# Reordering two splits between matmul stages and copying the router scores to SBUF in a Perceiver block

## The diff under test

Three edits. GpSimd makes the low halves of the four value parts of w_qkv before it clears v_bd, and no longer waits for the split of the projection before adding the bias rows. ScalarE and VectorE split the projection matrix behind the four key tiles (and on VectorE behind the last value tile). VectorE copies the transposed scores from PSUM to the SBUF tile score_T, and the searches read that tile.

```diff
@@ gpsimd
+            weights_low(range(4))
             pool.wait_ge(v_ps, B * NS)
             pool.memset(v_bd[:], 0.0).then_inc(vbd_zero, 1)
             pool.wait_ge(vbd_zero, 1)
...
             pool.wait_ge(vbd_zero, 3)
-            weights_low(range(12))
+            weights_low(range(4, 12))
             pool.wait_ge(rows_in, 32)
-            pool.wait_ge(proj_split, 2)
             add_row_bias(1, bout_rows)
@@ scalar
             values_out(6)
+            for n in range(4):
+                heads_high(n, kl_halves, n)
+                qkv_high((8 + n,))
             act.wait_ge(proj_in, 64)
             for i in range(2):
                 act.activation(proj_hi[:, :, i, :], proj_twice[:], ACT.Identity,
                                scale=head_mask[:, i:i + 1]).then_inc(proj_hi_done, 1)
-            for n in range(4):
-                heads_high(n, kl_halves, n)
-                qkv_high((8 + n,))
             values_out(7)
@@ vector
             values_out(6)
+            for n in range(4):
+                heads_low(n, kl_halves, n)
+            values_out(7)
             for i in range(2):
                 dve.wait_ge(proj_hi_done, i + 1)
                 dve.scalar_tensor_tensor(out=proj_lo[:, :, i, :], in0=proj_twice[:], scalar=head_mask[:, i:i + 1],
                                          in1=proj_hi[:, :, i, :].bitcast(F32), op0=ALU.mult,
                                          op1=ALU.subtract).then_inc(proj_split, 1)
-            for n in range(4):
-                heads_low(n, kl_halves, n)
-            values_out(7)
@@ vector, router
             dve.wait_ge(scoreT_ps, 1)
-            scores = ps[0:E, 7, :]
+            link(dve.tensor_copy(score_T, ps[0:E, 7, :]))
             for b in range(B):
-                ins = dve.max(top_w[:, b, :], scores[:, L * b:L * (b + 1)])
+                ins = dve.max(top_w[:, b, :], score_T[:, L * b:L * (b + 1)])
             link(ins)
             for b in range(B):
-                ins = dve.max_index(top_i[:, b, :], top_w[:, b, :], scores[:, L * b:L * (b + 1)])
+                ins = dve.max_index(top_i[:, b, :], top_w[:, b, :], score_T[:, L * b:L * (b + 1)])
             link(ins)
```

## The program it belongs to

```python
# x 8x64x512, ctx 8x512x512, 16 heads of 32, FEAT 128, 16 experts, capacity 8
x = x + cross_attention(layernorm(x), ctx, ctx)         # softmax attention, biases
def linear_attention(x):                                # elu1(t) = t + 1 if t > 0 else exp(t)
    q, k, v = heads(x @ w_qkv)
    q = elu1(einsum('bhnd,hdf->bhnf', q, proj_matrix))
    k = elu1(einsum('bhnd,hdf->bhnf', k, proj_matrix))
    kv = einsum('bhnf,bhnd->bhfd', k, v)
    z = 1 / (einsum('bhnf,bhf->bhn', q, k.sum(axis=2)) + 1e-8)
    return (einsum('bhnf,bhfd->bhnd', q, kv) * z) @ w_out + b_out
x = x + linear_attention(layernorm(x))
def experts(x):                                         # each expert picks 8 tokens per batch row
    scores = softmax(x @ gate_w.T).transpose(0, 2, 1)
    top_w, top_idx = top_k(scores, 8)
    h = gelu(x[top_idx] @ Wg.T) * (x[top_idx] @ Wu.T)
    out = scatter_add(zeros, top_idx, (h @ Wd.T) * top_w)
    return out + (gelu(x @ Ws_g.T) * (x @ Ws_u.T)) @ Ws_d.T
x = x + experts(layernorm(x))
```

## Baseline

| | |
|---|---|
| median of three runs | 668.29 us (668.26 to 669.16) |
| profiled execution: its time, its span | 669.16 us, 667.4 us |
| TensorE busy (matmul) | 638.6 us, 96% |
| VectorE busy | 313.8 us, 47% |
| ScalarE busy | 254.5 us, 38% |
| GpSimd busy | 34.8 us, 5% |
| granted TensorE clock, mean | 0.997 |
| chain that ended last | PE 76%, DMA 9%, DVE 8%, ACT 4%, issue 2%, SPq 1% |

### One profiled run, no edit

How to read it: one execution, slowest core, us unless ns; L and a number is a source line. 1 busy time by engine, 2 the same in 40 slices (tenths; PEclk the granted TensorE clock), 3 DMA queues, 4 the chain that set the end, 5 groups by cost and what they waited for, 6 DMA issues and landing times.

```text
span 667.4 us, 10401 instructions
## 1 busy us (share of the span) xinstructions
PE 638.6 (96%) x4216; PEld 415.3 (62%) x4216; DVE 313.8 (47%) x645; ACT 254.5 (38%) x486; POOL 34.8 (5%) x38
## 2 busy tenths in 40 slices
PE   6989999999999999999999988999999999998997
PEld 5758777777878786678978565444443444443433
DVE  4965636344553615754778774423323232313123
ACT  5645536454544535546684342112121221111210
POOL 0300000000000001535000000000000000000000
PEclk9999999999999999999999998999999999999999
DMA  8211010110340000031229714999999999999961
GB/s 298 97 63 64 2 65 0 65 36 29 110 207 0 2 1 2 1 111 29 101 108 398 302 77 175 376 362 392 390 416 410 410 402 400 391 376 398 365 263 69
DMA packets 14347, 129.55 MB, mean 194 GB/s; under 512 B 2720, under 2 KB 2848, under 8 KB 6240
## 3 DMA queue, kind: packets, MB, share of 16 engines
q1 hardware_dynamic: 12576, 127.15, 49.0%
q10 hardware_dynamic: 1728, 1.77, 0.8%
HBM read 125.90 MB, written 1.05 MB: 190 GB/s over the span
## 4 chain that ended last, share of the span: by engine, by line
PE 76%; DMA 9%; DVE 8%; ACT 4%; issue 2%; SPq 1%; DVEq 0%; ACTq 0%
PE ps L1211 23%; PE ps L1495 14%; DMA w_u<-in_wu 8%; PE ps L1532 7%; PE ps L1405 5%; PE ps L1505 4%; PE ps L1281 4%; PE ps L1354 3%; PE ps L1545 3%; PE ps L1257 3%; PE ps L1292 2%; PE ps L1322 2%; PE ps L1444 2%; PE ps L1456 1%; DMA v_s<-in_wv 1%
## 5 line engine op out<-in xcount | busy, mean ns | idle before, releaser
L1495 PE MATMUL ps<-w_u,x_slot 128*64 128x512 f32 x256 | 58.1, 595 | 2.7 <-DMA w_u<-in_wu 2.7
L1495 PE MATMUL ps<-w_g,x_slot 128*64 128x512 f32 x256 | 58.1, 595 | 1.4 <-ACT x_slot L779 0.8
L1532 PE MATMUL ps<-w_d,hid_T 128*64 128x512 f32 x256 | 58.1, 596 | 0.7 <-issue 0.7
L582 ACT ACTIVATE probs<-ps,neg_max 128x512 f32<-128x512 f32 x64 | 43.5, 688 | 39.1 <-DVE neg_max L898 39.1
L741 ACT ACTIVATE hid<-ps 128x512 f32<-128x512 f32 x24 | 14.4, 598 | 102.6 <-PE ps L1495 76.8
L1211 PE MATMUL ps<-wv_hi,ctx_hi 128*128 128x512 f32 x128 | 51.6, 403 | 0.7 <-ACT v_s L563 0.7
L1211 PE MATMUL ps<-wv_lo,ctx_hi 128*128 128x512 f32 x128 | 50.0, 390 | 0.0
L878 DVE COPY probs_T<-ps 128x512 f32<-128x512 f32 x28 | 19.4, 692 | 64.9 <-PE ps L1281 64.9
L1211 PE MATMUL ps<-wv_hi,ctx_lo 128*128 128x512 f32 x128 | 49.8, 389 | 0.0
L898 DVE TENSOR_REDUCE neg_max<-ps 128x1 f32<-128x512 f32 x64 | 39.7, 682 | 18.4 <-PE ps L1257 18.3
L1073 DVE TENSOR_TENSOR hid<-hid,ps 128x512 f32<-128x512 f32 x24 | 16.5, 687 | 66.5 <-PE ps L1495 36.9
(11 more groups left out here) (247 smaller groups left out, 1187.3 us busy)
## 6 DMA issues: line engine op xcount, KB each, us to landing
w_u<-in_wu SPq DMA_DIRECT2D x16, 2048.0 KB, 17.0
w_d<-in_wd SPq DMA_DIRECT2D x16, 2048.0 KB, 13.4
w_g<-in_wg SPq DMA_DIRECT2D x16, 2048.0 KB, 14.3
ctx_raw<-in_ctx SPq DMA_DIRECT2D x7, 1024.0 KB, 4.8
w_qkv<-in_wqkv SPq DMA_DIRECT2D x1, 3072.0 KB, 15.1
ws_g<-in_wsg SPq DMA_DIRECT2D x1, 2048.0 KB, 8.0
ws_u<-in_wsu SPq DMA_DIRECT2D x1, 2048.0 KB, 7.8
ws_d<-in_wsd SPq DMA_DIRECT2D x1, 2048.0 KB, 21.2
```

The costliest lines, as they stand in the source:

```text
L582: act.activation(probs[:, p, :], bank(SCORE[p]), ACT.Exp, bias=neg_max[:, p:p + 1], scale=1.0, accum_out=row_sum[:, p:p + 1]).then_inc(exp ...
L1495: ins = pe.matmul(ps[64 * fh:64 * (fh + 1), dst, :], x_slot[:, e, dt, :], weights[e % 2][:, dt, BANK * fh:BANK * (fh + 1)], start=(dt == 0 ...
L1532: ins = pe.matmul(ps[64 * fh:64 * (fh + 1), 6 + side(n), :], hid_T[:, side(n), j, 64 * fh:64 * (fh + 1)], w_d[e % 2][:, KT * fh + j, :], s ...
```

## A guess before measuring

The prediction took TensorE, busy for 96% of the span, to bound the kernel. Its terms summed as 668.3 - 0.3 + 0.4 + 0.6 = 669.0 us, within 667.6 to 670.4 us.

## Measured

Run time went up by 1.1%.

The changed kernel took 674.85 us (four runs, 672.86 to 676.87) beside 668.27 us for the kernel before: ratio 1.0107, interval 1.0067 to 1.0147. Timed again later, it took 673.17 us beside 667.13 us: ratio 1.0103, interval 1.0077 to 1.0129. It is slower by about 6 to 7 us.

The account below looks back on a forecast made before the run.

Parts of the forecast that it names:

- First step: Value weights' low halves ahead of the v_bd clearing: most of 1.7 us of VectorE delay goes; 0.3 us off.
- 0.21 us of visible idle time: TensorE's only visible idle time up to the last residual, taken to mean it hardly waits for VectorE's chain; 0.3 us off.
- Second step: Projection split behind the key tiles: at its old 2.48 us it ends at 311.65 us, TensorE waits 0.6; 0.4 us on.
- strongest other outcome: GpSimd's bias additions stretch the moved split by 1.7 us: kernel 670.5 us; slower by over 0.2% had chance 0.28.
- 0.27 us wait for k_feat: TensorE's wait just after the projection split, claimed to give back some of the 0.6 us wait.
- had long been met: GpSimd's removed wait for the projection split, claimed to have been long met at 308.85 us; no time counted.
- Third step: Score copy out of PSUM: 0.69 us fully on the path, sixteen searches perhaps slightly shorter; 0.6 us on, net.
- Fourth step: Expert stage starts when routing ends, its weight loads wait for buffers TensorE frees: it should pass the shift on.

## Review

### Why the prediction was wrong

I forecast 669.0 us, within 667.6 to 670.4 us, and no change as the likeliest. It was about 1% slower. The main cause is that two of the three moves put a VectorE instruction on the path beside a GpSimd stretch that held it off: a normalisation beside the clearing of v_bd (5.03 us instead of 1.47, TensorE's work 2.8 us later) and the low half of the projection matrices beside the bias additions (4.24 us instead of 2.48, TensorE's work 2.4 us later). Together these two cost all but 0.04 of the 0.99% that the edits cost when made alone. No run had both overlaps removed from the changed kernel at once.

**First step: "most of this 1.7 us goes", and 0.3 us off.** The 1.7 us are what GpSimd's subtractions of the value weights cost VectorE in the kernel before: 0.92 us on the first tile's normalisation (1.47 instead of 0.55) and 0.77 us on the small product ahead of it (0.93 instead of 0.16; the forecast gives 0.77 as its length). With the subtractions made ahead of the clearing of v_bd this was to shrink. The step failed, in sign and size. The forecast took the subtractions away from under the first tile's normalisation and did not ask what GpSimd would do there instead: the 5.2 us clearing of v_bd. The normalisation took 5.03 us (before: 1.47), ending 0.27 us behind the clearing. With GpSimd's new order alone the kernel was 0.42% slower (669.74 us beside 667.29). With the same order and the clearing held back until three tiles were normalised, the normalisation took 0.55 us and the kernel 667.22 us beside 667.32. That shows the overlap as the cause of the 2.8 us. It also shows the hoped-for 0.3 us to be nothing: TensorE's stretch from the first to the last residual of the cross attention is 17.92 us without a hold-up of the first three tiles and 17.91 us with the old one. TensorE has other work queued there.

The 0.21 us of visible idle time, from which the step argued, says what a faster VectorE can give. It does not say what a slower one can take: that depends on how long the work ahead in TensorE's own order lasts. It lasted for the old hold-up of 1.7 us and not for the new one of 4.5 us (5.03 less 0.55). ScalarE passed the delay on: its probs_T copies stand behind the second tile's square root, so TensorE waited 2.07 us for copies whose input had long been there.

The trace tells which VectorE instructions are held off. Beside the one long clearing, the 512-element tensor-scalar from SBUF to SBUF waited; the tensor-tensor of 128x1 just before it, 0.31 us into the clearing, took its usual 0.16 us. Beside GpSimd's subtractions, in the kernel before, the same tensor-tensor took 0.93 us. The Trainium skill, SBUF — State Buffer, in the section "SBUF: two separate sides", says that VectorE and GpSimd share a pair of ports as "an exclusive lock, not a bandwidth split"; that a VectorE instruction in a two-port mode competes for it, one with two SBUF inputs only against GpSimd work that reads SBUF. The rows above agree with a lock (the normalisation ended just behind the clearing) and with the clause on two inputs; no row tells the mode in which the normalisation ran. The page has the lock held for one instruction. That agrees with the subtractions, between which VectorE got in. It does not agree with the run in which the clearing was cut into 16 queued parts of 0.41 us: they held VectorE off to the last one (the normalisation took 5.59 us, the kernel 670.84 us beside 667.13). With a wait of GpSimd on each part the hold-up was all but gone (0.69 us, and 667.16 us beside 667.32). Here the measurement decides. What in the short queued clearings keeps VectorE out was not found.

**Second step: the split of the projection matrices, placed behind the key tiles, keeps "its old 2.48 us", TensorE waits 0.6 us, 0.4 us on.** The place was right, the duration was not. In its new place the split runs while GpSimd adds the bias rows; it took 4.24 us and GpSimd's additions 6.98 us instead of 5.02, and TensorE waited 2.27 us. The forecast named exactly this as its strongest other outcome, with 1.7 us more (1.76 measured) and a time of 670.5 us. That 1.7 us fitted so closely is in part luck, as it was carried over from two other instructions. By the forecast's own terms it gives 669.0 + 1.7 = 670.7 us, and either figure lies above the top of its range. It should have been the likeliest case, since both instructions were in the trace and GpSimd's subtractions had been seen to stretch VectorE. This move alone took 670.83 us beside 667.29, 0.53% more. The 0.27 us wait for k_feat, which was to give some back, did: with this move alone 0.25 us came back by the time the indices are spread.

The forecast also passed over the removed wait of GpSimd for the split: it "had long been met". That was so in the old order. In the new one it would have kept the bias additions behind the split. Put back into the changed kernel, it brought the split down to 2.48 us and TensorE's wait to 0.51 us, close to the 0.6 us that the forecast had for a split without overlap.

**Third step: the copy of the scores is on the path, 0.6 us on net.** This held up to the spreading of the indices, which came 0.62 us later: copy 0.68 us, eight maxima in 1.10 us against 1.14, TensorE's wait up from 1.3 to 1.9 us. The forecast left out what the longer idle stretch may do to TensorE's clock, which is open (last section). With the copy alone the kernel took 667.71 us beside 667.29, which its interval (0.9990 to 1.0019) does not tell from no change.

**Fourth step: the expert stage passes the shift on.** It did, roughly. The three stretches up to the spreading lost 5.4 us and the timed kernels differ by 6.0 to 6.6 us. Among executions with one mean granted clock, 0.997, the changed kernel took 672.5 to 673.1 us (four) and the kernel before 665.3 to 668.5 us with a median of 667.6 (28, from the three later timings), which is 5.1 us apart. The profiled pair alone would mislead: its spans differ by 2.1 us, as the changed one reached the first residual 1.6 us earlier and its expert stage happened to be 1.5 us shorter.

### What to carry to other kernels

When work is moved on GpSimd or VectorE, list what the other one of the two runs in the old place and in the new one, and price the pair. Look at what slides into the gap as well as at what leaves it. Before a wait is dropped because it never waited, ask whether it was keeping two things apart once the order changes. In this kernel the long clearing cost nothing in its old place, where VectorE stood idle and then read PSUM; nor when held back behind the third normalisation, nor cut up with GpSimd waiting between the parts.

### What the runs showed that I had not expected

Sixteen queued clearings of 0.41 us held a VectorE instruction off as long as one of 5.2 us did, while queued subtractions of 1.29 us let it in between: in the kernel before, two VectorE instructions (0.93 and 1.47 us) got through during four subtractions.

TensorE's granted clock does not fall in each execution of the same code. In the gather, the products behind the spreading of the indices, it lay at the lower level (0.50, 1.2 GHz) for some microseconds in some traces and not in others. TensorE had been idle just before, for 1.3 us, or for 1.9 us in kernels with the score copy. A window of 5 us of the kernel before (spreading at 401.11 us), and one of the changed kernel with GpSimd's wait put back (spreading at 404.52 us); the third figure from the end is the mean granted clock:

```profile
400.00:405.00 5.00, 3.55 (x15) 2.92 (x16) 4.18 (x8) 1.17 (x2) 0.00 (x0) 0.77 0.00 0
```

```profile
405.00:410.00 5.00, 4.65 (x34) 4.18 (x33) 3.35 (x6) 2.94 (x6) 0.00 (x0) 1.00 0.00 0
```

From the spreading to the first expert product it took 6.38 us in the three traces without the fall, 7.6 to 7.8 us in the five with a short one and 8.9 to 9.0 us in the two with a long one. Both of the long ones have the score copy (the copy alone, and the changed kernel traced again), but so have one short one (the changed kernel) and one without the fall (the wait put back). Over all executions whose clock is on record, a mean granted clock of 0.999 or more was seen in 1 of 26 with the copy and in 30 of 87 without it. So the copy's longer idle stretch may well make the fall more frequent or longer; no run tests it, and the time of the copy alone (667.71 us beside 667.29) shows no clear cost.

The changed kernel's executions at a mean granted clock of 0.997 took 672.5 to 673.1 us, those at 0.990 to 0.992 took 674.2 to 677.5 us. So, as an estimate from these figures, some 2 us of its first median (674.85 us) and under 1 us of its second (673.17 us) may be clock. Which idle stretch brought it down in the slower ones can't be said, as none of them was traced.
